# A top-4 expert layer folded into one stage: two halves of the tokens, tiles of 128 rows, weights resident on chip, rows gathered back

**Profiler page.** How to read it: one execution, slowest core, us unless ns; L and a number is a source line. 1 busy time by engine, 2 the same in 40 slices (tenths; PEclk the granted TensorE clock), 3 DMA queues, 4 the chain that set the end, 5 groups by cost and what they waited for, 6 DMA issues and landing times. The chain is left out here.

```text
span 2548.1 us, 40348 instructions
## 1 busy us (share of the span) xinstructions
PE 1638.0 (64%) x10632; PEld 1433.4 (56%) x10632; DVE 1452.3 (57%) x4004; ACT 1026.3 (40%) x2155; POOL 846.2 (33%) x990
## 2 busy tenths in 40 slices
PE   2029925999527887307936999359998366088870
PEld 2029924889516766306925999238887344077660
DVE  4202265532378888601257887758886764077765
ACT  0014414633116666103414777336665133066650
POOL 1455524845320000074511000010000057657771
PEclk9999956999859999558967999569999578588985
DMA  6628722157413221023224331022221021166655
GB/s 189 231 69 233 215 74 78 43 152 215 127 59 96 85 84 43 11 93 91 76 79 113 103 99 53 2 69 80 73 83 34 1 67 55 55 169 181 180 143 173
DMA packets 195285, 259.32 MB, mean 102 GB/s; under 512 B 36992, under 2 KB 148480, under 8 KB 193952
## 3 DMA queue, kind: packets, MB, share of 16 engines
q1 hardware_dynamic: 171744, 208.00, 28.7%
q0 software_dynamic: 23360, 49.20, 5.4%
HBM read 163.12 MB, written 93.97 MB: 101 GB/s over the span
## 5 line engine op out<-in xcount | busy, mean ns | idle before, releaser
L1807 PE MATMUL a_pso<-Y,select 128*128 128x128 f32 x3072 | 412.8, 279 | 4.1 <-ACT Y L1901 2.9
L554 POOL DMA_INDIRECT in_rows<-Y,sent_to x320 | 332.9, 1040 | 239.2 <-issue 99.2
L1807 PEld LDWEIGHTS a_pso<-Y,select 128*128 128x128 f32 x3072 | 379.5, 192 | 22.8 <-ACT Y L1901 10.3
L942 POOL DMA_INDIRECT out_rows<-m_yr,ids x220 | 212.7, 967 | 234.4 <-DVE ids L1126 189.3
L1742 POOL COPY select<-a_vx 128x64 f32<-128x64 f32 x192 | 45.4, 237 | 729.0 <-PE a_pso L1807 706.9
L1069 ACT ACTIVATE m_hf<-m_psu,m_b 128x256 f32<-128x256 f32 x284 | 116.7, 470 | 361.6 <-PE m_psu L1011 361.5
L1024 PEld LDWEIGHTS m_psy<-m_raw,m_hf 128*128 128x128 f32 x1760 | 213.3, 192 | 5.5
L1272 POOL DMA_INDIRECT out_rows<-m_yr,ids x190 | 190.4, 1002 | 76.3 <-issue 49.4
L1786 PE MATMUL a_pss<-a_ring,a_stat 128*128 128x512 f32 x384 | 177.0, 476 | 60.0 <-DMA a_stat<-stat_rows 37.3
L1011 PE MATMUL m_psu<-m_xt,m_raw 128*128 128x256 f32 x880 | 214.1, 387 | 1.8 <-DVE m_xt L1115 1.2
L1024 PE MATMUL m_psy<-m_raw,m_hf 128*128 128x128 f32 x1760 | 213.7, 275 | 0.0
(11 more groups left out here) (258 smaller groups left out, 3578.1 us busy)
## 6 DMA issues: line engine op xcount, KB each, us to landing
select<-in_rows SPq DMA_DIRECT2D x205, 136.0 KB
m_raw<-in_L0f_w SPq DMA_DIRECT2D x41, 512.0 KB, 3.7
m_raw<-in_L0x_w SPq DMA_DIRECT2D x39, 512.0 KB
m_raw<-in_L3f_w SPq DMA_DIRECT2D x99, 192.0 KB
a_ring<-mov_rows SPq DMA_DIRECT2D x576, 32.0 KB
a_stat<-stat_rows SPq DMA_DIRECT2D x72, 256.0 KB, 4.2
in_rows<-xn SPq DMA_DIRECT2D x7, 2448.0 KB, 32.0
n_got<-out_rows SPq DMA_DIRECT2D x24, 512.0 KB, 4.0
```

What stands on the lines that cost most here:

```text
L554: pool.indirect_dma_start(k.in_rows[:], bass.IndirectOffsetOnAxis(ap=k.sent_to[:, j, i:i + 1], axis=0), rows[:, i], None).then_inc(sem, 16)
L942: pool.indirect_dma_start(k.out_rows[:], bass.IndirectOffsetOnAxis(ap=k.ids[:, n:n + 1], axis=0), yr[:, b % OUT, i], None).then_inc(y_out[ ...
L1807: last = pe.matmul(pso[j % 2][:, D * o:D * o + D], window, prob[:, j % 2, g, D * (h % 4):D * (h % 4) + D], start=r == 0, stop=r == OCT - 1)
```

**Starting point.**

| what | us |
|---|---|
| median of three runs | 2549.55 |
| the profiled execution, its own time | 2549.83 |
| its span, first to last instruction | 2548.1 |
| from the first instruction of the last routing to the end of the span | 542.5 |
| the last routing, 2005.7 to 2057.5 | 51.8 |
| the shared part beside the sends, 2058.6 to 2146.9 | 88.3 |
| the blocks, 2229.6 to 2480 | 250 |
| the last phase with its load, 2501.2 to 2548.1 | 46.9 |

**Computes.**

```
logits = flat @ router_w.T + router_bias
scores = softmax(logits);  topk_scores, topk_idx = top_k(scores, 4)
topk_scores = topk_scores / clip(topk_scores.sum(-1), 1e-12, None)
h = silu(einsum('nd,ehd->neh', flat, gate_w)) * einsum('nd,ehd->neh', flat, up_w)
expert_out = einsum('neh,edh->ned', h, down_w)
out = (take(expert_out, topk_idx) * topk_scores[:, :, None]).sum(axis=1)
out = out + (silu(flat @ sgate_w.T) * (flat @ sup_w.T)) @ sdown_w.T
x = x + out
```

**Patch.** The three phases become one, `gated_phase`, which is called with the logits and the output. The routing is done for 16 token tiles at a time (operands of 512 columns), and POOL sends the 64 row sets of a half as soon as DVE has that half's row numbers. The rows of a half are sorted into NT = 96 tiles of 128 rows with their own part of the two DRAM buffers. All 32 experts' weights lie in `wres` on chip, loaded in two DMAs, unsplit; PE reads the expert of a tile from the table into a register and uses it as an address in `wres`. The four products of a tile (turn the rows, gate and up, turn the hidden rows, down) are plain float32 with the rows as the stationary operand. 24 of the 32 shared steps run ahead of the tiles, 8 behind them. Result tiles go back to DRAM in order by plain DMAs on SP; POOL gathers the four rows of each token with 128 indirect DMAs, each half after all tiles of that half are stored, and DVE adds them one by one. The engine programs, cut:

```diff
-        route_phase(k, "r7", 32, 4, logits(32), "softmax", blocks=95, size=256)
-        glu_phase(k, "m7", 32, 4, 95, a["L3f_w"], shared=4)
-        finish_phase(k, out, 4)
+        early.close()
+        gated_phase(k, "m7", 32, 4, a["L3f_w"], 4, logits(32), out)
...
+    HALF = TILES // 2
+    NT = -(-(HALF * D * top // D + E - 1) // 2) * 2
+    NP = NT // 2
+    FIRST = 8192 // WC
+    steps = CHUNKS * shared
+    pre = steps * 3 // 4
+    XIN, YOUT, GOT = 6, 4, 16
...
+        def tile_steps(lo, hi, one):
+            for s in range(lo - 4, hi):
+                for stage, ahead in (("turn", 4), ("first", 3), ("back", 1), ("second", 0)):
+                    if lo <= s + ahead < hi:
+                        one(s + ahead, stage)
...
+        def _(sp):
+            for n in range(shared):
+                sp.dma_start(raw[:, n], w_dram[:, (E + n) * WC:(E + n + 1) * WC]).then_inc(w_in.sem, 16)
+                sp.wait_ge(w_in.sem, w_in.done(n))
+            sp.dma_start(wres[:, :FIRST * WC], w_dram[:, :FIRST * WC]).then_inc(res_in.sem, 16)
+            sp.wait_ge(known.sem, known.done(1))
+            sp.dma_start(wres[:, FIRST * WC:], w_dram[:, FIRST * WC:E * WC]).then_inc(res_in.sem, 16)
+            def fetch(q):
+                if q % NP == 0:
+                    sp.wait_ge(sent[q // NP].sem, sent[q // NP].done(HALF * top - 1))
...
+            for q in range(2 * NP):
+                if q + XIN < 2 * NP:
+                    fetch(q + XIN)
+                sp.wait_ge(ykept.sem, ykept.done(2 * q + 1))
+                sp.dma_start(k.out_rows[q * UP:(q + 1) * UP]..., yr[:, q % YOUT]).then_inc(y_out[q % YOUT].sem, 16)
+            for c in range(CHUNKS):
+                sp.wait_ge(finished.sem, finished.done(c))
+                sp.dma_start(out[:, cols(c)], k.X[:, cols(c)]).then_inc(stored.sem, 16)
...
+        def _(pool):
+            for h in range(2):
+                pool.wait_ge(routed.sem, routed.done(h))
+                for i in range(h * HALF, h * HALF + HALF):
+                    for j in range(top):
+                        pool.indirect_dma_start(k.in_rows[:], ..., k.rows[:, i], None).then_inc(sent[h].sem, 16)
+            for h in range(2):
+                for v in range(YOUT):
+                    pool.wait_ge(y_out[v].sem, y_out[v].done(((h + 1) * NP - 1 - v) // YOUT))
+                for g in range(h * HALF * top, (h + 1) * HALF * top):
+                    i, j = place_of(g)
+                    if g >= GOT:
+                        pool.wait_ge(weighed.sem, weighed.done(g - GOT))
+                    pool.indirect_dma_start(got[:, g % GOT], None, k.out_rows[:(h + 1) * NT * D], ...)
...
+        def _(pe):
+            def one(n, stage):
+                if stage == "turn":
...
+                    pe.transpose(pst[n % 2], xr[:, n // 2 % XIN, n % 2], k.ident[:]).then_inc(turned.sem, 1)
+                elif stage == "first":
+                    expert[n] = pe.value_load(k.expert_of[0:1, n:n + 1], min_val=0, max_val=E - 1)
+                    pe.wait_ge(kept.sem, kept.done(n))
...
+                    pe.matmul(psg[n % 2], xt[:, n % 2], wres[:, bass.ds(expert[n] * WC, UP)], start=True, stop=True)
+                elif stage == "back":
+                    pe.wait_ge(rows_done.sem, rows_done.done(n))
...
+                    pe.transpose(psh[n % 2], hrow[:, n % 3], k.ident[:]).then_inc(hturned.sem, 1)
+                else:
+                    pe.wait_ge(hkept.sem, hkept.done(n))
...
+                    pe.matmul(psr[n % 2], ht[:, n % 2], wres[:, bass.ds(expert.pop(n) * WC + UP, D)], ...)
+            pe.wait_ge(known.sem, known.done(1))
+            shared_steps(0, pre)
...
+            pe.wait_ge(res_in.sem, res_in.done(1))
+            tile_steps(0, NT, one)
+            tile_steps(NT, 2 * NT, one)
...
+            shared_steps(pre, steps)
...
+        def _(act):     # in one(): copy of the turned rows, silu of the gate half, copy of the result
...
+        def _(dve):
+            for h in range(2):
+                route(h)
...
+                elif stage == "second" and n >= NT + 8:
+                    for g in range((n - NT - 8) * 2 // 3, (n - NT - 7) * 2 // 3):
+                        add_row(g)
+            shared_steps(0, pre)
+            tile_steps(0, NT, one)
+            tile_steps(NT, 2 * NT, one)
+            shared_steps(pre, steps)
+            for g in range((NT - 8) * 2 // 3, 2 * HALF * top):
+                add_row(g)
```

More of the change, by code:

```diff
@@ L1147, in _, with gated_phase @@
                 keep_rows(b)
-def glu_phase(k, name, E, top, blocks, w_dram, shared):
+def gated_phase(k, name, E, top, w_dram, shared, logits, out):
     nc = k.nc
@@ new lines, in gated_phase @@
+        before = k.sb(f"{name}_before", [128, 128], BF16, here)
+        full = k.sb(f"{name}_full", [128, 128], F32, here)
+        diag = k.sb(f"{name}_diag", [128, 128], F32, here)
+        nblk = k.sb(f"{name}_nblk", [128, E], F32, here)
+        upto = k.sb(f"{name}_upto", [128, E], F32, here)
+        first_row = k.sb(f"{name}_first", [128, E], F32, here)
+        past = k.sb(f"{name}_past", [128, E], F32, here)
+        tab = k.sb(f"{name}_tab", [128, 1], F32, here)
+        psa = [k.ps(f"{name}_psa{u}", here, (128, 2 * CH)) for u in range(2)]
@@ new lines, in gated_phase @@
+        psb = [k.ps(f"{name}_psb{u}", here, (128, 2 * CH)) for u in range(2)]
+        ps_in, ps_all, ps_tab = psa[0][:, :W], psa[1][:, :W], psb[0][:, :D]
+        psu, psy, psz = psa, [b[:, :CH] for b in psb], psb[0][:, CH:]
+        pst, psr = [b[:, :D] for b in psb], [b[:, CH:CH + D] for b in psb]
+        psg, psh = [a[:, :UP] for a in psa], [a[:, CH:CH + D] for a in psa]
+        const = k.chain("constants")
+        link = k.chain("dve_steps")
+        ready = k.counter("rev_ready", 1, slots=0)
@@ L1211, in out_of @@
[L1211 to L1225, removed]
+        x_in = [k.counter(f"tile_in{v}", 2 * NP // XIN, 16, slots=0) for v in range(XIN)]
+        y_out = [k.counter(f"tile_out{v}", 2 * NP // YOUT, 16, slots=0) for v in range(YOUT)]
@@ L1228, in _ @@
         def _(sp):
[L1229 to L1253, removed]
@@ new lines, in _ @@
+            for h in range(2):
+                pe.wait_ge(masks.sem, masks.done(h))
+                pe.matmul(ps_in, before[:], by_expert(bits[:]), start=True, stop=True)
+                pe.matmul(ps_all, ones[:], by_expert(bits[:]), start=True, stop=True).then_inc(counted.sem, 1)
+                pe.wait_ge(tabled.sem, tabled.done(h))
+                pe.matmul(ps_tab, full[:], diag[:], start=True, stop=True).then_inc(spread_out.sem, 1)
+            def up(t):
+                n, c = t % shared, t // shared
+                xh, xl = (k.xn[:, part, c * CH:c * CH + CH] for part in range(2))
+                pe.wait_ge(wlow.sem, wlow.done(n))
@@ L1363, in curve @@
+            for n in range(shared):
+                act.wait_ge(w_in.sem, w_in.done(n))
+                act.activation(wh[:, n], raw[:, n], ACT.Copy).then_inc(whigh.sem, 1)
             def curve(t):
```

482 lines of the change are left out of this document (251 added, 231 removed).

**After the run.** Run time went down by 2.5%.

The changed kernel takes 2487.01 us (median of 4 runs, 2485.25 to 2488.52) against 2550.53 for the kernel before on the same chip: a ratio of 0.9749, interval 0.9736 to 0.9763. Its profiled execution took 2485.25 us with a span of 2483.4. The forecast was 2491 in 2440 to 2575, and faster at 0.79. The total was right.

A forecast was written before the change was run, and what follows sets the result against it. Routing, then POOL's 318 indirect DMAs at 1.31 us, then the last phase bound the kernel. Tiles ending at 2387.6 plus a 101 us tail gave 2489, 59 under the old span, so 2491; range 2440 to 2575.

The forecast's parts named there:

- Routing and sends: Start of the phase: half 0 ready at 2033, then 128 sends of 1.31 us, half 1's ending at 2201.
- The ratio of 0.57 between the widths: In routing on DVE: 512 columns take 0.69 us against 1.22 for 1024; 26 us taken for a half.
- Shared part: Shared steps ahead of the tiles: start unchanged, 9.74 us a chunk, two of eight moved behind, ending at 2127.4.
- Tiles: Loop of 192 tiles at 1.32 us plus 7 us of pipeline filling: 260 us, ending at 2387.6.
- The array term: PE's four products in a tile, plain float32 at full clock: 0.55 us.
- If nothing overlaps: In each tile on PE: register load and array work run one after the other, 0.77 + 0.55 = 1.32 us.
- Hidden load (rival): In the tiles, PE's register load overlaps array work: 1.10 us a tile, 42 us less, 2449; chance 0.21.
- Bare load at half clock (rival): In the tiles, PE stops empty at each load, clock 0.50: 1.87 us a tile, 2597; chance 0.14.
- Gathers: POOL's 128 indirect DMAs at 1.31 us each; half 1's last 54 exposed after the tiles, 71 us.
- Dear gathers: Rival on POOL: a gather costs 2.3 us, total 2562; chance 0.05 together with halves not overlapping.
- The halves do not overlap (rival): Half 0's gathers do not run beside half 1's tiles: 84 us back, 2575; chance 0.05 with costly gathers.
- The tail: After the tiles: gather 74 waits for add 58 until 2413, then 54 gathers, landing, add and store; 101 us.

The follow-up runs named there:

- The joined run: Changed kernel, but the first tile's rows are fetched only when both halves are sent; 2566.99 us, single run.
- the deeper order: Changed kernel with the turn back issued two steps ahead of its second product, turn and first product one step earlier; 2483.74 us, or 2429.11 without bounds test.

**Why the prediction was right, and where it was not.**

*Routing and sends: right.* Half 0's numbers were put at 2033, the first send starts at 2031.37; the last send starts at 2197.84, so 1.311 us each. The ratio of 0.57 between the widths set an addition on 512 columns beside a reduction of 1024; like for like, DVE's two widest operations fell from 1.90 to 1.02 us and from 1.22 to 0.69, by 0.54 and 0.57, so the price held. The second table was put at 2061; it is written at 2059.0 to 2059.3.

*Shared part: 4 us too long, at its start.* The last addition to x starts at 2122.2, and the first turn of a tile at 2123.1 and not 2127.4. The price of a chunk, 9.74 us, was right; the start was not. First product before and after, and DVE's copies of the first and the fifth chunk after:

```profile
2062.80 0.79 PE L115 MATMUL m_psu<-xn,m_wh 128*128 128x512 f32 x1 [6.57 <-DVE m_wl L1427]
```

```profile
2059.83 0.77 PE L115 MATMUL m_psa<-xn,m_wh 128*128 128x512 f32 x1 [0.86 <-DVE expert_of L1506]
2074.45 0.68 DVE L1528 COPY m_ys<-m_psb 128x512 f32<-128x512 f32 x1
...
2113.47 0.68 DVE L1528 COPY m_ys<-m_psb 128x512 f32<-128x512 f32 x1
```

(2113.47 - 2074.45) / 4 = 9.76 us a chunk. The forecast had put the start at no change ("I count 0"), though it names the reason: before, PE waited for weights that were fetched after the table and then split (the wait for `m_wl`); now they are on chip, and the first product follows the table by half a us. That is 3.0 us. The other 1.7 lie in the first chunk, from its first product to its copy 16.3 us before and 14.6 now. The granted clock stands at 0.50 for 5.7 us of it before and 4.1 now, and at 1.00 after that; PE is busy for 15.49 of 16.30 us before, 14.57 of 14.60 now. That half 0's rows would be there in time, and the 83 us of waiting go, was right.

*Tiles: right in sum, wrong in both terms.* The stage was forecast at 260 us (192 x 1.32 + 7) and took 264.8. The array term was "0.55 us", with "two columns' worth of time" for plain float32. The run without loads shows 0.88. The step that failed is the count of products: the earlier trace rows give 1.73 us to 8 records of 256 columns, and each product shows as two records, so 8 records are 4 products, 0.43 us each. With 0.43 and 0.22 for the two products and 0.11 for each turn the sum is 0.87. The Trainium skill, page "FP8 and Floating Point Precision", section "TensorE Precision Notes", gives true float32 four passes; for the two products the trace agrees with the page (four times 256 columns at 2.4 GHz are 0.43 us), and "the trace disagrees" was a misreading. The second step, "If nothing overlaps", failed the other way: with 0.88 of array work it would have given 0.77 + 0.88 = 1.65. In fact the array works while the sequencer loads, and the pace is the sequencer's line of items, some 0.66 us for load and test (the price of the second load in the run with two) and 0.69 for all else. That the sum 0.77 + 0.55 = 1.32 met this line at 1.35 is chance. The prediction named the sequencer's load but not its other half: waits, addresses and issues at 0.1 us each.

*Hidden load (rival): out.* The array does go on while a register is loaded, as the rival said, but its price of 1.10 assumed that the load was the sequencer's whole work. The Trainium skill, page "TensorE: Matmul & The Clock Gate", section "Architectural detail", gives TensorE's queue a depth of 64; no run here shows that depth to decide anything, since the sequencer's items were the bound before it.

*Bare load at half clock (rival): out.* The clock was 0.99 to 1.00 through the tiles. Even with two loads a tile it was 0.85 in the mean.

*Gathers: slightly dear.* From 2411.30 to 2477.99 lie 53 steps of 1.258 us, 66.7 us, where 54 of 1.31 were forecast, rounded to 71: 4.3 us. Of these 2.7 are the price of a step; most of the rest is one step too many, since the landing counts from the start of the last gather. Dear gathers are out.

*The halves do not overlap (rival): out.* Half 0's 64 gathers start from 2259.39 to 2368.98, all beside half 1's tiles. They took 110 us and not 84, because 40 of them waited for DVE's adds (41.9 us in all), and that cost nothing, as forecast. The joined run does not test this rival: it takes away another overlap, of half 1's sends with half 0's tiles, so its 80 us beside the rival's 84 are no confirmation.

*The tail: right, step for step.* Half 1's first gather 2390.58 (2390.4 forecast), number 74 at 2411.30 behind the add (2413), a chain of gathers from there. The last landing on the chain that ended last:

```profile
2477.99 2.57 DMA m_got<-out_rows,sent_to
```

The span ends at 2483.4 and not 2489: 4.3 us of the 5.6 less are from the gathers, 1.7 from the earlier add, and 0.4 go the other way, mostly in the last landing (2.57 for 2.3).

**What to carry to other kernels.**

Before pricing a product on the array, count its records: divide the instructions of a line by the products the code issues. Where a loop of small products takes its addresses from registers, add up the sequencer's items (loads, bounds tests, waits, address arithmetic) as a bound of its own beside the array's and the copies'; an item that is met or short still costs its step. Then order matters in sequence: cut items first, and deepen the pipeline once the sequencer has time to spare, since the same deepening was worth 3 us before and 29 after.

**What the runs showed that was not expected.**

- A loaded value's bounds test is nearly as dear as the load: without it the deeper order's pace falls from 1.329 to 1.062 us, 0.27 a tile, with the load's own record at 0.30.
- The same register load does not always last as long: 0.301 us in the median in the changed kernel, 0.363 when it follows a product directly. A busy array alone does not explain it, since with the deeper order and no test PE is busy for 98% and the median is 0.301. Why was not tried.
- Over the same stretch, 2210 to 2300, the granted clock went to and fro between 0.50 and 1.00 in the run with two loads (PE busy for 70% of it) and stood at 1.00 in the run with four more waits (69%). No run here tells what made the difference.
- Two waits of PE ride on one sequencer item, so waits are cheaper in pairs than one by one.
